# A shorter head and one layernorm chain per turn in a state-space layer, and a weight split moved into the router

### What is the reference?

```python
# layer 0, sequence mixing (2 heads of 128, state 64)
dt, Bm, Cm = split(x @ W_xproj.T)
dt = softplus(dt + dt_bias);  A = -exp(A_log)
y = ssd(x_heads * dt, A * dt, Bm, Cm) + x * D      # segment sums of A*dt, exp, products
x = layernorm(x + y)
# layer 0, feed forward
x = layernorm(x + gelu(x @ w1 + b1) @ w2 + b2)      # 256 -> 1024 -> 256
# layer 1: random-feature attention, then
logits = xf @ router_w.T + expert_bias              # 8 experts, top 2, softmax
out = sum over 2 shared experts of silu(x @ sw1.T) * (x @ sw3.T) @ sw2.T
    + the two chosen routed experts, weighted
x = layernorm(x + out)
```

### What does the change do?

In the mixer's head, the per-head constants come by one broadcast DMA in place of nine, the softplus and the sums are made for chunks 0 and 1 first, and those of chunks 2 to 7 (projected ahead of turn 0 on PE) are finished between turns 0 and 1. The split of w2 also moves there. The 13 clears of xg move from the start into turns 1 to 7. In a turn, VectorE takes the statistics of the mixed and of the fed rows and runs one chain for both (128x8 in place of 128x4 operands); ScalarE applies both scales after gelu tile 3 (before: tiles 2 and 4), and takes the exponentials of the next turn's sums after tile 4 (before: tile 0). The split of the shared weights and of the shared phase's first chunk moves into the router phase, its low part from GpSimd to VectorE.

```diff
 # mixer, SyncE
-            for n in range(STEPS):
-                sp.dma_start(xts[:, n], xt[n]).then_inc(first_in[n], 16)
-            sp.dma_start(wraw[:, 0], flat(w1)).then_inc(s["raw_in0"], 16)
-            sp.dma_start(wraw[:, 1], flat(w2)).then_inc(s["raw_in1"], 16)
...
+            for n in range(FIRST):
+                load_turned(n)
+            sp.dma_start(xr[:, 0], x[0]).then_inc(xr_in[0], 16)
+            sp.dma_start(w1raw, flat(w1)).then_inc(s["raw_in0"], 16)
+            for n in range(FIRST, 4):
+                load_turned(n)
+            store_rows(0)
             load_sums(0)
             load_growth(0)
+            for n in range(4, STEPS):
+                load_turned(n)
+            sp.dma_start(w2raw, flat(w2)).then_inc(s["raw_in1"], 16)
+            sp.dma_start(xr[:, 1], x[1]).then_inc(xr_in[1], 16)
 # mixer, GpSimd
-            for n in range(ZERO_DMAS):
+            def clear(n):
                 gp.dma_start(cleared[n], zeros[:]).then_inc(zeros_done, 16)
             def body(i, k):
+                if not isinstance(i, int) or 1 <= i < STEPS:
+                    clear(2 * i - 2)
+                if not isinstance(i, int) or 1 <= i < STEPS - 1:
+                    clear(2 * i - 1)
 # mixer, TensorE
+            pe.wait_ge(s["w_in"], 16)
+            step_sizes(0)
+            project(0)
+            keys_by_row(0)
+            pe.wait_ge(s["bc_out"], 1)
+            products()
             pe.wait_ge(s["masks_in"], MASKS)
+            sums_of(0)
+            step_sizes(1)
+            body(0, 0)
+            sums_of(1)
+            pe.wait_ge(s["dec_ready"], 4)
+            pe.wait_ge(s["rows_out"], 4)
             pe.wait_ge(s["w_lo"], 2)
-            turns(pe, body)
+            turns_after(pe, body)
 # mixer, ScalarE
+            act.dma_start(heads[:], per_head.partition_broadcast(P)).then_inc(s["heads_in"], 16)
...
-                    if m == 0 and ahead:
-                        decays(i + 1)
...
-                    if m == 2:
+                    if m == 3:
                         apply_mixed(i)
-                    if m == 4:
                         apply_fed(i)
+                    if m == 4 and ahead:
+                        decays(i + 1)
 # mixer, VectorE
             def body(i, k):
-                if ahead:
-                    running(i + 1)
                 if has_ssd(i):
                     mixed(i, k)
                     ve.wait_ge(s["y_read"], i + 1)
-                    row_stats(ch, 0, BATCH)
-                    scales(ch, 0, s["mixed_scales"])
+                ch = Chain(ve, s["dve_own"], OWN)
+                ch.turn(i)
+                row_stats(ch, 0, BATCH)
+                if has_ssd(i):
                     new_state(i)
                 if ends_ffn(i):
                     fed(i - 2, k)
                     ve.wait_ge(s["z_ready"], i - 1)
-                    row_stats(ch, BATCH, N)
-                    scales(ch, BATCH, s["fed_scales"])
+                row_stats(ch, BATCH, N)
+                scales(ch)
                 if ahead:
+                    running(i + 1)
                     queries(i + 1)
...
+            body(0, 0)
+            ve.wait_ge(s["w2_hi"], 1)
+            ve.tensor_tensor(flat(w2s[:, 1]), w2raw, flat(w2s[:, 0]).bitcast(F32), ALU.subtract).then_inc(s["w_lo"], 1)
+            step_sizes(1)
+            turns_after(ve, body)
 # router: SyncE also loads the 6 pieces; ScalarE, then VectorE
+                if i < NCH:
+                    act.wait_ge(raw_in[i % 2], 16 * (i // 2 + 1))
+                    act.activation(swhlf[:, 0, i * CC:(i + 1) * CC], raw[:, i % 2], ACT.Copy).then_inc(s["raw_hi"], 1)
...
+            V.tensor_copy(sxhl[:, 0, 0], ps[:, T:T + KD, :]).then_inc(s["xhi_ready"], 1)
+            V.tensor_tensor(sxhl[:, 0, 1], ps[:, T:T + KD, :], sxhl[:, 0, 0].bitcast(F32), ALU.subtract).then_inc(s["xlo_ready"], 1)
+            for n in range(NCH):
+                ve.wait_ge(s["raw_hi"], n + 1)
+                V.tensor_tensor(swhlf[:, 1, cols], raw[:, n % 2], swhlf[:, 0, cols].bitcast(F32), ALU.subtract).then_inc(s["raw_lo"], 1)
 # shared: the loads, the splits, the first transposes and the waits on raw_lo are gone
-            split_x(0, 0)
-
-            ve.wait_ge(s["raw_lo"], NCH)
+            prime(ve, [s["xhi_ready"], s["xlo_ready"]])
```

More of the change, by code:

```diff
@@ L128, in is_turn, with phase_mixer @@
     return isinstance(j, int) and 2 * j + k == n
-def phase_mixer(nc, x, xt, w, dtb, alog, dskip, masks, w1, b1, w2, b2, later, ident, x2, xg, zeros_done, arow, drow):
+def phase_mixer(nc, x, xt, w, per_head, masks, w1, b1, w2, b2, later, ident, x2, xg, zeros_done, arow, drow):
     NB = BATCH * HEADS0
@@ L195, in phase_mixer @@
         spare = sb("spare", [P, ZERO_ROWS], I32)
+        w1raw = h[:].rearrange("p m n -> p (m n)")
+        w2raw = w2raw_[:]
+        dtb_sb, nega, dsk = heads[:, 0:NB], heads[:, NB:2 * NB], heads[:, 2 * NB:2 * NB + HEADS0]
+        parts = (slice(0, FIRST), slice(FIRST, STEPS))
         ps = ctx.enter_context(nc.psum_tensor("b_ps", [P, 8, 512], F32))
@@ L234, in turns, with turns_after @@
             body(0, 0)
+            turns_after(eng, body)
+        def turns_after(eng, body):
             body(1, 1)
@@ L286, in body @@
                     sp.dma_start(xr[:, k], x[i + 2]).then_inc(xr_in[k], 16)
+                    if isinstance(i, int) and i == 0:
+                        store_rows(1)
+                    sp.wait_ge(s["s_ready"], i + 2)
+                    load_sums(i + 2)
                     sp.wait_ge(s["cs_ready"], i + 2)
@@ L434, in body @@
                         down(i - 2, MT + m - 2)
[L436 to L450, removed]
@@ L451, in _ @@
-            mm.then_inc(s["proj"], 1)
-            pe.wait_ge(s["masks_in"], MASKS)
[L453 to L459, removed]
@@ L460, in _, with step_sizes @@
-            pe.wait_ge(s["rows_out"], 1)
-            pe.transpose(ps[0:STEPS * NB, O + 1, P:2 * P], dec[:, 0].rearrange("p c n -> p (c n)"), ids[:]).then_inc(s["rows_turned"], 1)
+            def step_sizes(part):
+                for n in range(parts[part].start, parts[part].stop):
+                    pe.wait_ge(first_in[n], 16)
+                    for b in range(BATCH):
+                        for kd in range(KD):
+                            at = (n * BATCH + b) * HEADS0
+                            mm = pe.matmul(ps[:, H + part, at:at + HEADS0], xts[:, n, kd, b * P:(b + 1) * P], wsb[:, kd, 0:HEADS0],
+                                           start=kd == 0, stop=kd == KD - 1)
+                mm.then_inc(s["proj"], 1)
@@ new lines, in sums_of @@
+            def sums_of(part):
+                af = a[:, parts[part]].rearrange("p c n -> p (c n)")
+                n_rows = NB * (parts[part].stop - parts[part].start)
+                pe.wait_ge(s["a_ready"], part + 1)
+                pe.transpose(ps[0:n_rows, O + 1, 0:P], af, ids[:]).then_inc(s["rows_turned"], 1)
+                for n, mask in enumerate((tri, strict, ones)):
+                    mm = pe.matmul(ps[:, O, n * n_rows:(n + 1) * n_rows], mask[:], af, start=True, stop=True)
+                mm.then_inc(s["cum_ready"], 1)
+                pe.wait_ge(s["dec_ready"], 2 * part + 1)
+                pe.wait_ge(s["rows_out"], 2 * part + 1)
+                pe.transpose(ps[0:n_rows, O + 1, P:2 * P], dec[:, 0, parts[part]].rearrange("p c n -> p (c n)"), ids[:]).then_inc(s["rows_turned"], 1)
@@ L465, in _ @@
         @block.scalar
         def _(act):
[L467 to L471, removed]
@@ L472, in _ @@
-            for dst, src in consts:
-                act.dma_start(dst, src).then_inc(s["consts_in"], 16)
-            for dst, src in ((ids[:], ident), (b1s[:], b1), (b2s[:], b2.partition_broadcast(P))):
+            act.dma_start(heads[:], per_head.partition_broadcast(P)).then_inc(s["heads_in"], 16)
+            for dst, src in ((ids[:], ident), (tri[:], masks[0]), (strict[:], masks[1]), (ones[:], masks[2])):
                 act.dma_start(dst, src).then_inc(s["masks_in"], 16)
+            act.dma_start(after[:], later).then_inc(s["later_in"], 16)
@@ L477, in evacuate @@
+            for dst, src in ((b1s[:], b1), (b2s[:], b2.partition_broadcast(P))):
+                act.dma_start(dst, src).then_inc(s["bias_in"], 16)
             def evacuate():
@@ L530, in body, with softplus @@
                         evacuate()
-                    if m == 2:
+                    if m == 3:
                         apply_mixed(i)
-                    if m == 4:
                         apply_fed(i)
+                    if m == 4 and ahead:
+                        decays(i + 1)
                     if m in (5, 6) and has_ssd(i):
                         turned_high(i, k, m - 5)
-            act.wait_ge(s["consts_in"], CONSTS)
-            act.activation(neg[:], nega[:], ACT.Exp).then_inc(s["nega_done"], 1)
+            def softplus(part):
+                lgf = [lg[:, n, parts[part]].rearrange("p c n -> p (c n)") for n in range(4)]
```

(174 more changed lines are left out.)

110 lines of the change are left out of this document (37 added, 73 removed).

### What does the profiler show before the change?

The page is one execution under the profiler, slowest core; times in us unless marked ns, Lnnn a source line. Parts: engine busy times, 40 slices in busy tenths (PEclk is TensorE's granted clock), DMA queues, the critical chain, the costliest instruction groups (busy, mean ns, idle before and its releaser), DMA issues. The chain is left out here.

```text
span 1750.8 us, 34766 instructions
## 1 busy us (share of the span) xinstructions
PE 1442.3 (82%) x12416; PEld 1251.3 (71%) x12416; DVE 933.3 (53%) x2169; ACT 675.4 (39%) x1243; POOL 522.0 (30%) x401
## 2 busy tenths in 40 slices
PE   0759999942997987988988548999997999999980
PEld 0648888841775765665766546888886999999980
DVE  0187677434676666676575132444443555555545
ACT  0136566431343343443433113222222555555541
POOL 2004434421133433424310016123110344444440
PEclk9569999985899989979988558999998999999995
DMA  9121220021012312312200319222113888888866
GB/s 375 72 98 49 89 68 19 25 77 60 13 62 73 120 60 76 118 49 92 84 25 26 103 59 361 73 77 70 48 52 75 253 234 232 234 237 240 235 157 197
DMA packets 109049, 204.34 MB, mean 117 GB/s; under 512 B 19632, under 2 KB 82608, under 8 KB 102704
## 3 DMA queue, kind: packets, MB, share of 16 engines
q1 hardware_dynamic: 79360, 143.94, 25.2%
q0 software_dynamic: 23088, 54.31, 10.8%
q10 hardware_dynamic: 6528, 5.13, 1.0%
HBM read 144.79 MB, written 58.55 MB: 116 GB/s over the span
## 5 line engine op out<-in xcount | busy, mean ns | idle before, releaser
L1919 PE MATMUL e_ps<-e_xhl,e_whl 128*128 128x256 f32 x1872 | 249.2, 283 | 3.3 <-DMA e_whl<-wlo 3.0
L1919 PEld LDWEIGHTS e_ps<-e_xhl,e_whl 128*128 128x128 f32 x1872 | 233.9, 190 | 3.9 <-issue 3.9
L1650 PE MATMUL d_ps<-d_xhl,d_whl 128*128 128x512 f32 x768 | 192.7, 401 | 12.9 <-DVE d_g L1714 7.6
L1650 PEld LDWEIGHTS d_ps<-d_xhl,d_whl 128*128 128x128 f32 x768 | 143.9, 193 | 42.8 <-DVE d_g L1714 8.1
L1816 POOL DMA_INDIRECT xs<-e_y,e_slot_id x78 | 122.5, 1571 | 84.4 <-ACT e_y L1846 69.8
L1899 PE MATMUL e_ps<-e_whl,e_ghl 128*128 128x256 f32 x936 | 137.7, 282 | 0.5 <-DVE e_ghl L1994 0.5
L1131 ACT ACTIVATE c_qf<-c_cf,c_fc 128x512 f32<-128x512 f32 x64 | 46.2, 721 | 230.6 <-DVE c_cf L1253 230.6
L311 POOL TENSOR_TENSOR b_hhl<-b_h,b_hhl 128x512 fp32r<-128x512 f32 x64 | 85.5, 1337 | 152.6 <-ACT b_hhl L523 87.4
L1982 DVE TENSOR_TENSOR e_g<-e_ps,e_act_h 128x256 f32<-128x256 f32 x156 | 66.2, 425 | 114.2 <-ACT e_act_h L1860 114.0
L1899 PEld LDWEIGHTS e_ps<-e_whl,e_ghl 128*128 128x128 f32 x936 | 120.5, 188 | 0.7 <-ACT e_ghl L1870 0.7
L1714 DVE TENSOR_TENSOR d_g<-d_ps,d_act_h 128x512 f32<-128x512 f32 x64 | 44.2, 690 | 130.5 <-PE d_ps L1650 109.6
(11 more groups left out here) (300 smaller groups left out, 2740.5 us busy)
## 6 DMA issues: line engine op xcount, KB each, us to landing
e_whl<-wlo SPq DMA_DIRECT2D x39, 1024.0 KB, 5.1
e_whl<-wlo SPq DMA_DIRECT2D x39, 512.0 KB
c_eraw<-in_expert_w POOLq DMA_DIRECT2D x24, 512.0 KB, 4.7
wlo<-c_elo POOLq DMA_DIRECT2D x24, 512.0 KB, 3.0
wall<-in_expert_w SPq DMA_DIRECT2D x8, 1536.0 KB, 22.3
xg<-b_zeros POOLq DMA_DIRECT2D x13, 780.0 KB, 27.7
e_xr<-xg SPq DMA_DIRECT2D x39, 260.0 KB, 3.7
b_xts<-in_x_t SPq DMA_DIRECT2D x14, 512.0 KB, 5.5
```

What stands on the lines that cost most here:

```text
L1650: mm = pe.matmul(ps[:, H + 2 * (m % 2) + w, :], whl[:, wp, e, lo:lo + P], xhl[:, k, xp, kd, :], start=q == 0, stop=q == 3 * KD - 1)
L1919: mm = pe.matmul(ps[:, H + m, w * SLOT:(w + 1) * SLOT], whl[:, k, wp, lo:lo + P], xhl[:, k, xp, kd, :], start=q == 0, stop=q == 3 * KD - 1)
```

### What were the times without the change?

| what | value |
|---|---|
| timed median | 1754.32 us |
| the profiled execution's own time / its span | 1752.45 us / 1750.8 us |
| mean granted TensorE clock | 0.892 |
| busy PE, PEld, DVE, ACT, POOL | 82%, 71%, 53%, 39%, 30% |
| `a` (step size times A) written, L587 | 79.22 us |
| first row sums scanned, L604 | 87.56 us, 2.29 us long |
| turn 0 and turn 1 begin on PE, L355 | 98.38 us, 118.82 us |
| two later turns begin on PE, L355 | 248.50 us, 281.09 us |
| router phase begins; shared phase begins | 976.16 us; 1037.89 us |
| 13 clears of xg on the POOL queue, 780 KB each | issued from 4.32 us, 27.7 us to landing |

### Did it help?

The edit saved 3.4% of the run time.

The changed kernel takes 1695.82 us (median of 4, 1691.99 to 1699.23) against 1755.86 us before (now the median of 4 runs): a ratio of 0.9659, with a 95% interval of 0.9631 to 0.9687. It is 60 us faster, where 44 were forecast, and lies just under the forecast range of 1698 to 1724. The profiled execution of it took 1696.51 us, with a span of 1694.9 us.

A forecast was written before the change was run, and what follows sets the result against it. It took a serial head held by the constants' DMAs, a loop bound by TensorE and a seam waiting for the weight split: 1754.3 - 34 + 6 - 18 + 2 = 1710 us, range 1698 to 1724.

The forecast's parts named there:

- Head: Start to turn 1: first matmul near 8 us, turn 0 near 50, turn 1 near 85 instead of 118.82, minus 34.
- What lies between turns 0 and 1: Turn 0 of 20.4 us plus some 4, then w2 split (2.3), second softplus (6) and sums (3).
- Loop: Mixer turns, bound by TensorE: table loads stall 0.8 us a turn over 6 turns, plus 1.4 in the drain: plus 6.
- the later exponentials: At gelu tile 4, their table loads precede the transposed rows' split that the next turn awaits: 0.8 us a turn.
- The 1.4 us of extra statistics in the drain: End of the mixer loop: extra statistics cost 1.4 us, part of the loop's plus 6.
- merging the chains gains nothing: In the loop, the merged chain frees VectorE, which bounds nothing there, so it gains nothing.
- Seam: Start of shared phase: third tile starts near 1047.5 instead of 1065.93, minus 18, with plus 2 for first loads.
- The 2 us charged to the router: Router phase: the splits fit under its logits; plus 2 us for the first loads.
- Attention: Attention phase: the forecast sum has no term for it.

The follow-up runs named there:

- second execution: The changed kernel again, unedited, measured beside another kernel of the study: 1693.78 us, ratio 0.9650 to before.
- the old loop: The changed kernel with the loop body of before on VectorE and ScalarE (two layernorm chains, old order of ScalarE): 1689.72 us, ratio 0.9650 to before.

### Why was the prediction wrong?

The direction and both main mechanisms were right: the head waits for transfers, the seam for a weight split. The size was not: 44 us forecast, 60 measured.

The main cause of the gain is that TensorE no longer stands idle for the first 41 us. Beside its own weights it waited for thirteen transfers of constants, the last issued at about 10 us, that shared the DMA engines with 8 MB of other loads and 10 MB of clears. With only the clears moved, its first matmul came at 25.51 us and the kernel took 1738.8 us against 1753.6. With the clears moved, the per-head constants in one broadcast issued first, and TensorE waiting for its own weights alone, it came at 6.95 us, turn 1 started at 84.93 instead of 118.82, and the kernel took 1724.1 us against 1754.6. The changed kernel starts turn 1 at 79.41 (81.38 in a second execution). So 34 of the 39 us of the head are that idle time. How much of it the single broadcast brings beside the shorter wait was not run. The Trainium skill, "DMA: Bandwidth & Descriptors", section "Issuing engines are not separate DMA queues", says that transfers started by ScalarE, SyncE or GpSimd run on the same 16 DMA engines and interleave. The traces agree: moving GpSimd's clears freed 15.6 us for a constant issued by ScalarE.

The second cause is the seam. The matmuls of the shared experts waited for a split of their weights that now runs in the router phase. With only the router and shared phases changed, the kernel took 1733.8 us against 1753.6. The two causes together, each measured alone, come to 50 us by the medians and 53 by the ratios, out of 60.

Step by step:

- **Head, forecast 34 us, measured 39.4 (37.4 in the second execution).** The first matmul was forecast near 8 us and came at 7.10. Turn 0 was forecast near 50 and came at 45.72 and 47.51. Chunks 2 and 3 are projected while the sums travel through DRAM (32 projections, 4.25 us in the first execution and 6.83 in the second), then TensorE waits 6.90 and 3.20 us for chunks 4 to 7 and projects them in 13.8. The forecast gave no such parts, so which of them it had too large stays open. What lies between turns 0 and 1 was forecast at 35 us and took 33.7. The term was right in kind and 3 to 5 us too small.
- **Loop, forecast 6 us slower, measured no slower (0.6 us faster over turns 1 to 9). This is the step that failed.** It said that the later exponentials bring their table loads ahead of the split of the transposed rows, which the next turn waits for, and so stall each turn by 0.8 us. The first half happened: the two table loads of 1.28 us, which the kernel before has too, moved from early in a turn to just ahead of that split. (The Trainium skill, "ScalarE: Activation LUTs", section "What ACT_TABLE_LOAD costs", gives 1283 ns for the load, as the traces show.) The stall did not, because the split had time to spare: its last low part ended 1.88 us ahead of the next turn's first matmuls before the change, and ends 0.19 us ahead of them now. A turn stays at 32.5 us against 32.6. The 1.4 us of extra statistics in the drain run before the last fed rows are ready: from the last down matmuls to the next phase it is 17.8 us against 17.6. That merging the chains gains nothing in a loop bound by TensorE was right: in 5 turns VectorE is busy for 109 us instead of 118, and with the two chains and the old order put back turns took 32.6 us.
- **Seam, forecast 16 us net, measured 21.6.** From the first load of the shared phase to the end of its third tile it is 12.2 us against 32.6, so 20.5 us; the forecast compared only starts and got 18. The third tile alone took 4.60 us before, while in the changed kernel all three take 9.97. The 2 us charged to the router don't show: it took 60.7 us against 61.7, and in all profiles 60.7 to 63.6 with either code.
- **Attention, forecast unchanged.** It took 4.7 us more in the first profile and 590.8 us, as before, in the second, so it explains none of the result.

The terms miss by 5.4, 6.6 and 5.6 us, all on the same side, so they add instead of cancelling. The range of 1698 to 1724 leaned on the loop's 6 us, which was an estimate with no row that showed a stall; without them the same sum gives 1704, and a range as wide around it would have held the measured time.

Part of the change costs time in turn 0. With the two layernorm chains and the old order put back, turn 0 took 30.2 us instead of 33.7 or 33.9, and the kernel 1689.7 us against 1693.8 and 1695.8. The intervals of these times overlap, and against the kernel before that ran beside each, the ratios are 0.9650 for the old loop and 0.9650 and 0.9659 for the changed one. So the cost is shown for turn 0 and not for the whole kernel. What starting on two chunks brings by itself was not run alone; what remains of the head for it, the new order of the loads and the later split of w2 together is 3.6 to 5.5 us (84.93 to 81.38 or 79.41), with the cost in turn 0 already paid.

### What carries over to other kernels?

Look at what releases the first instruction of the busiest engine: if a few bytes hold it, issue them first, and let each engine wait only for what it reads; bulk writes that nobody needs soon belong behind it. Work that saves an engine's time gains nothing where another engine bounds the loop, and a chain merged for the loop can lengthen a first turn that has only half of its inputs. Before pricing work that moves ahead of a wait, follow it to the instruction that waits and read how early the result stands ready there: here 1.88 us of slack took the whole delay.

### What did the runs show that was not expected?

- The same 32 projections (128x2) took 4.25 us in one execution of the changed kernel and 6.83 us in another, and 64 more of them 13.8 us in both. In the first, TensorE was busy for 13.96 of 14 us of those 64 and its granted clock read 0.50, the lower level of 1.2 GHz, all the while. In the second, the granted clock reads 1.00 there, at the same durations, and also over the 32 that took 6.83 us. So the granted clock of the first 50 us of a profile doesn't explain these durations by itself.
- An untouched phase can differ by 4.7 us between two executions of the same code (591.2 and 595.9 us of attention, and 590.3 to 593.5 in the other six profiles), which is a twelfth of the effect under study. One profile does not give a stage's time to better than that.
- The 10 MB of clears cost the old order 15.6 us ahead of the first matmul, and the new order 7.8 to 9.6 us at turn 0; what they delay depends on what is issued behind them.
